# An attention layer: the first stage's buffers move into the attention's ring, and the first head's loads are issued before the first stage ends

## The edit

The ring, the penalty buffers, and the places of keys and queries are allocated ahead of the first stage (`Streams`), and the first stage's large buffers lie in them: `w_ada` in slots 2 and 3, `wq_loaded` in 4, `xin` in 5, `xm` in 6, `wk_loaded` and `v_out` in 7, `mask_in` in penalty slots 2 and 3, `pen` in 4 to 7. Values leave by one store a super-tile, issued by ScalarE, in runs of 128 elements (before: four stores, issued by SyncE, in runs of 32). In the last super-tile SyncE issues the first head's keys, queries and slots 0 and 1 before the third query projection's stores, and slots 2 and 3 and then the penalty's store after the last one. GpSimd masks slot 0 within the first stage. The waits for the last stores go from the end of the first stage into the attention: ahead of slot 4's load (penalty, `xm`), slot 7's (keys, queries, values), and ahead of the first writes of `probT`.

```diff
+class Streams:
+    EARLY = 2
+    ...
+class Stored:
+    def all_groups(self, eng):
+        for s in self.groups:
+            eng.wait_ge(s, 16 + NU * self.per_tile)
+        eng.wait_ge(self.values, 16 + NU * 16)
+    def first_values(self, eng):
+        eng.wait_ge(self.values, 16 + NS * 16)
 ...
-        w_ada = sb("w_ada", [P, DB, 2 * D])
+        w_ada = streams.ring[:, 2:4, :].rearrange("p a (c n) -> p (a c) n", n=2 * D)
-        xin = sb("xin", [P, QT, D])
+        xin = streams.ring[:, 5, :].rearrange("p (t n) -> p t n", n=D)
-        xm = sb("xm", [P, QT, D])
+        xm = streams.ring[:, 6, :].rearrange("p (t n) -> p t n", n=D)
-        pen = sb("pen", [P, QT, S], BF16)
+        pen = streams.penb[:, 4:8, :]
-        v_out = sb("v_out", [P, 4, D])
+        v_out = streams.ring[:, 7, :].rearrange("p (h t d) -> p h t d", h=H, t=QT)
-        STORES = 2 * 64 + 16
+        STORES = 2 * 64
+        PREFETCHED = Streams.EARLY + 2
 ...
+            pool.wait_ge(streams.bias_in[0], 16)
+            pool.wait_ge(streams.pen_in[0], 16)
+            nc.gpsimd.tensor_tensor(ring[:, 0, 0:POOL_MASKED], ring[:, 0, 0:POOL_MASKED], penb[:, 0, 0:POOL_MASKED], ALU.add).then_inc(streams.masked, 1)
 ...
+            def attention_tile(j):
+                sp.dma_start(streams.ring[:, j, :], side[0, j * P:(j + 1) * P, :]).then_inc(streams.bias_in[j], 16)
+                sp.dma_start(streams.penb[:, j, :], pen_scratch[0, :, j * S:(j + 1) * S]).then_inc(streams.pen_in[j], 16)
+            def attention_head():
+                sp.wait_ge(stored[0], 16 + NS * STORES)
+                sp.wait_ge(pen_stored, 16 + 16)
+                sp.dma_start(streams.keys[:, 0, :].bitcast(F32), of_head(k_rows, 0, 0)).then_inc(streams.k_in, 16)
+                sp.dma_start(streams.queries[:, 0, :].bitcast(F32), of_head(q_rows, 0, 0)[:, 0:TOK]).then_inc(streams.q_in[0], 16)
 ...
             def tile(u):
-                for g in range(NG):
+                for g in range(2 * DB):
                     if g == 6:
-                        sp.wait_ge(pen_ready, u * QT + QT)
-                        sp.dma_start(pen_scratch[...], pen[...]).then_inc(pen_stored, 16)
+                        if last_tile(u):
+                            attention_head()
+                            for j in range(Streams.EARLY):
+                                attention_tile(j)
+                        else:
+                            store_pen(u)
 ...
-                    else:
-                        sp.dma_start(v_heads[bass.ds(b * H, H), :, bass.ds((s * QT + i) * DH, DH)].rearrange("h p d -> p h d"),
-                                     v_out[:, i, :].rearrange("p (h d) -> p h d", h=H)).then_inc(stored[i], 16)
+                if not last_tile(u):
+                    store_xm(u + 1)
 ...
             tile(NU - 1)
-            for i in range(4):
-                sp.wait_ge(stored[i], 16 + NU * STORES)
-            sp.wait_ge(xm_stored, NU * 16)
-            sp.wait_ge(pen_stored, 16 + NU * 16)
+            sp.wait_ge(pen_ready, NU * QT)
+            sp.wait_ge(ada_used, 5)
+            for j in range(Streams.EARLY, PREFETCHED):
+                attention_tile(j)
+            store_pen(NU - 1)
 ...
+            def store_values(u):
+                b, s = u // NS, u % NS
+                act.wait_ge(proj_used, u * NG + NG + 4)
+                act.dma_start(v_heads[bass.ds(b * H, H), :, bass.ds(s * QT * DH, QT * DH)].rearrange("h p n -> p h n"),
+                              v_out.rearrange("p h t d -> p h (t d)")).then_inc(v_stored, 16)
 ...
                     copy_turned(u + 1)
+                store_values(u)
 ...
+        def after_first_stage(sp, j):
+            if j == PREFETCHED:
+                sp.wait_ge(stored.pen, 16 + NU * 16)
+                sp.wait_ge(stored.xm, NU * 16)
+            if j == R - 1:
+                stored.all_groups(sp)
```

More of the change, by code:

```diff
@@ L65, in chain, with __init__, of_head, phase_a @@
     return link
-def phase_a(nc, sem, x, timestep, mask, theta, phi, W_ada, b_ada, Wq, bq, Wk, bk, Wv, bv, freqs,
+class Streams:
+    EARLY = 2
+    def __init__(self, nc, sem, ctx):
+        with ExitStack() as rounded:
+            self.keys = rounded.enter_context(nc.sbuf_tensor("keys", [P, 2, S], F32R))
+            self.queries = rounded.enter_context(nc.sbuf_tensor("queries", [P, 2, TOK], F32R))
+        self.keys_again = ctx.enter_context(nc.sbuf_tensor("keys_again", [P, 2, S], F32))
+        self.queries_again = ctx.enter_context(nc.sbuf_tensor("queries_again", [P, 2, TOK], F32))
+        self.ring = ctx.enter_context(nc.sbuf_tensor("ring", [P, R, S], F32))
+        self.penb = ctx.enter_context(nc.sbuf_tensor("penb", [P, R, S], BF16))
+        self.bias_in = [sem(f"bias_in{i}") for i in range(R)]
+        self.pen_in = [sem(f"pen_in{i}") for i in range(R)]
+        self.k_in = sem("k_in")
+        self.q_in = [sem(f"q_in{i}") for i in range(2)]
+        self.masked = sem("masked")
+class Stored:
+    def __init__(self, groups, values, xm, pen, per_tile):
+        self.groups, self.values, self.xm, self.pen, self.per_tile = groups, values, xm, pen, per_tile
+    def all_groups(self, eng):
[4 more added lines that the diff above has]
+        eng.wait_ge(self.values, 16 + NS * 16)
+def of_head(rows, b, h):
+    group, member = b * DB + h // 4, h % 4
+    return rows[bass.ds(group, 1)].rearrange("o (r m) n -> (o m) r n", m=4)[bass.ds(member, 1)].rearrange("o r n -> (o r) n")
+PE_MASKED = 192
+POOL_MASKED = S - PE_MASKED
+def phase_a(nc, sem, streams, side, x, timestep, mask, theta, phi, W_ada, b_ada, Wq, bq, Wk, bk, Wv, bv, freqs,
             q_rows, k_rows, v_heads, xm_scratch, pen_scratch, ident, trig):
@@ L74, in sb @@
             return ctx.enter_context(nc.sbuf_tensor(name, shape, dt))
+        b_ada_all = sb("b_ada_all", [P, 2 * D])
+        emb_wide = sb("emb_wide", [P, 8, P])
         freq = sb("freq", [P, 2])
@@ L143, in phase_a @@
         stored = [sem(f"stored{i}") for i in range(4)]
+        v_stored = sem("v_stored")
         mask_ld = sem("mask_ld")
@@ L189, in _ @@
             sp.sem_inc(pen_stored, 16)
+            sp.sem_inc(v_stored, 16)
             for i in range(4):
@@ new lines, in attention_head, with store_pen @@
+            def attention_head():
[3 more added lines that the diff above has]
+                sp.dma_start(streams.queries[:, 0, :].bitcast(F32), of_head(q_rows, 0, 0)[:, 0:TOK]).then_inc(streams.q_in[0], 16)
+            def store_pen(u):
+                sp.wait_ge(pen_ready, u * QT + QT)
+                sp.dma_start(pen_scratch[bass.ds(u, 1)].rearrange("u p n -> (u p) n"),
+                             pen.rearrange("p t n -> p (t n)")).then_inc(pen_stored, 16)
@@ L198, in tile @@
             def tile(u):
                 b, s = u // NS, u % NS
-                for g in range(NG):
+                for g in range(2 * DB):
                     if g == 6:
-                        sp.wait_ge(pen_ready, u * QT + QT)
[L203 to L208, removed]
-                    else:
-                        sp.wait_ge(proj_used, u * NG + g + 5)
-                    i = g % 4
[L212 to L218, removed]
-                        sp.dma_start(v_heads[bass.ds(b * H, H), :, bass.ds((s * QT + i) * DH, DH)].rearrange("h p d -> p h d"),
-                                     v_out[:, i, :].rearrange("p (h d) -> p h d", h=H)).then_inc(stored[i], 16)
@@ new lines, in tile @@
+                        if last_tile(u):
[4 more added lines that the diff above has]
+                            store_pen(u)
+                    sp.wait_ge(staged, u * 2 * DB + g + 1)
+                    i = g % 4
+                    to = k_rows if g < DB else q_rows
+                    parts = (part_hi, part_lo, part_lo, part_hi) if g < DB else (part_hi, part_lo, part_hi, part_lo)
@@ L222, in _ @@
+                    for n, part in enumerate(parts):
+                        sp.dma_start(to[bass.ds(b * DB + i, 1), n * P:(n + 1) * P, bass.ds(s * TOK, TOK)].rearrange("o r n -> (o r) n"),
+                                     part[:, i, :].bitcast(F32)).then_inc(stored[i], 16)
+                if not last_tile(u):
+                    store_xm(u + 1)
             store_xm(0)
@@ L233, in load_x @@
             def load_x(u):
-                act.dma_start(xin[:], x[bass.ds(u, 1)].rearrange("u (t p) n -> p (u t) n", p=P)).then_inc(x_in, 16)
+                act.dma_start(xin, x[bass.ds(u, 1)].rearrange("u (t p) n -> p (u t) n", p=P)).then_inc(x_in, 16)
             def load_mask(u):
-                act.dma_start(mask_in[:], mask[bass.ds(u, 1)].rearrange("u (t p) n -> p (u t) n", p=P)).then_inc(mask_ld, 16)
+                act.dma_start(mask_in, mask[bass.ds(u, 1)].rearrange("u (t p) n -> p (u t) n", p=P)).then_inc(mask_ld, 16)
             def permute(w, loaded):
@@ L261, in penalty @@
                 nc.scalar.activation(pen[:, t, :], mask_in[:, t, :], ACT.Copy, scale=MASKED).then_inc(pen_ready, 1)
```

(73 more changed lines are left out.)

16 lines of the change are left out of this document (7 added, 9 removed).

## The program it belongs to

```python
emb = silu(sin_emb(timestep)) @ W_ada + b_ada          # B=2, S=2048, D=512, 16 heads of 32
scale, shift = split(emb[:, None, :], 2)
x = ln(src) * (1 + scale) + shift
q, k, v = heads(x @ Wq + bq), heads(x @ Wk + bk), heads(x @ Wv + bv)
scores = q / sqrt(32) @ k^T + attention_bias           # bias: [2, 16, 2048, 2048] f32
scores = where(src_mask, -inf, scores)
ctx = softmax(scores) @ v
x = x + ctx @ Wo + bo
h = ln(x) * g2 + beta2
y = x + gelu2(h @ W1 + b1) @ W2 + b2
out = rotate(y, theta, phi)                            # pairs of columns, angles per batch
```

## Baseline

| what | value |
| --- | --- |
| time, median of 3 runs | 3467.47 us (3467.09 to 3469.68) |
| the profiled execution's own time | 3466.98 us |
| its span in the profile | 3465.3 us |
| granted TensorE clock, mean | 0.993 |
| PE (TensorE) busy | 3400.5 us (98%) |
| DVE (VectorE) busy | 2464.9 us (71%) |
| ACT (ScalarE) busy | 1873.6 us (54%) |
| POOL (GpSimd) busy | 2121.7 us (61%) |
| moved by DMA | 913.80 MB, mean 264 GB/s |
| packets under 512 bytes | 93488 of 292942 |

### Profiler output for the unedited kernel

One profiled execution on the slowest core, in us unless ns is written; L12 is line 12 of the kernel. 1 busy time (PEld: TensorE's weight loads), 2 busy tenths in 40 slices (PEclk: granted clock), 3 DMA queues, 4 the chain that ended last, 5 costly groups with the idle time before them and its releaser, 6 DMA issues. The chain is left out here.

```text
span 3465.3 us, 60652 instructions
## 1 busy us (share of the span) xinstructions
PE 3400.5 (98%) x18230; PEld 1929.9 (56%) x18230; DVE 2464.9 (71%) x4130; ACT 1873.6 (54%) x2515; POOL 2121.7 (61%) x674
## 2 busy tenths in 40 slices
PE   7999799999999999999999999999899999999998
PEld 3444366666666666666666666666344444444443
DVE  5666599999999999999999999999434334343331
ACT  3222288888888888888888888888111111111010
POOL 0000499999899999899999999998303212221200
PEclk9999899999999999999999999999999999999999
DMA  8999999999999999999999999999823123122000
GB/s 293 338 339 340 355 371 342 349 349 353 394 346 350 348 344 351 400 345 348 351 348 347 394 351 350 348 344 314 238 46 85 43 49 79 42 65 62 12 12 13
DMA packets 292942, 913.80 MB, mean 264 GB/s; under 512 B 93488, under 2 KB 94000, under 8 KB 215600
## 3 DMA queue, kind: packets, MB, share of 16 engines
q1 hardware_dynamic: 243968, 818.77, 67.0%
q10 hardware_dynamic: 46384, 86.26, 7.1%
q0 software_dynamic: 2560, 8.39, 0.6%
HBM read 770.46 MB, written 142.87 MB: 264 GB/s over the span
## 5 line engine op out<-in xcount | busy, mean ns | idle before, releaser
L590 POOL TENSOR_TENSOR ring<-ring,penb 128x1856 f32<-128x1856 f32 x512 | 1904.5, 3755 | 502.1 <-DMA penb<-pen_scratch 417.6
L686 ACT ACTIVATE ring<-ring,low 128x2048 f32<-128x2048 f32 x512 | 1029.5, 2011 | 317.2 <-DVE low L655 317.2
L766 PEld LDWEIGHTS b_T<-ident,ring 128*128 128x128 f32 x8192 | 889.4, 141 | 431.2 <-DVE probT L639 428.8
L766 PE MATMUL b_T<-ident,ring 128*128 128x128 f32 x8192 | 1090.8, 276 | 3.9 <-DVE probT L639 3.9
L655 DVE CUSTOM_DVE_ANT_0 ring<-scores,ring 128x1024 f32<-128x1024 f32 x512 | 627.3, 1225 | 176.8 <-PE scores L732 153.0
L639 DVE COPY probT<-b_T 128x512 f32<-128x512 f32 x1024 | 703.6, 687 | 3.1 <-PE b_T L766 3.1
L655 DVE CUSTOM_DVE_ANT_0 ring<-scores,ring,low_part 128x1024 f32<-128x1024 f32 x512 | 653.1, 1276 | 0.4
L732 PE MATMUL scores<-keys,queries 128*128 (+1 forms) x2048 | 621.1, 424 | 21.1 <-DMA queries<-q_rows 16.8
L789 PE MATMUL bank_ctx<-probT,values 128*32 128x512 f32 x4096 | 545.3, 605 | 0.0
L696 ACT COPY probT<-b_T 128x512 f32<-128x512 f32 x1024 | 538.7, 576 | 0.9 <-PE b_T L766 0.9
L1118 ACT ACTIVATE keys_again<-scores,b_scaled 128x512 f32<-128x512 f32 x128 | 88.1, 688 | 732.5 <-PE scores L1342 732.4
(11 more groups left out here) (133 smaller groups left out, 1936.8 us busy)
## 6 DMA issues: line engine op xcount, KB each, us to landing
ring<-in_fside_Bx16xSxS SPq DMA_DIRECT2D x512, 1024.0 KB, 7.6
keys<-k_rows SPq DMA_DIRECT2D x64, 1024.0 KB, 8.5
values<-v_heads ACTq DMA_DIRECT2D x128, 256.0 KB, 6.6
queries<-q_rows SPq DMA_DIRECT2D x128, 256.0 KB, 8.0
ctx_scratch<-ctxp ACTq DMA_DIRECT2D x128, 256.0 KB, 6.7
penb<-ctx_scratch SPq DMA_DIRECT2D x120, 256.0 KB, 10.6
k_rows<-part_hi SPq DMA_DIRECT2D x64, 256.0 KB, 3.3
k_rows<-part_lo SPq DMA_DIRECT2D x64, 256.0 KB, 3.5
```

Of the source, the lines that this page charges most:

```text
L590: nc.gpsimd.tensor_tensor(ring[:, j, 0:POOL_MASKED], ring[:, j, 0:POOL_MASKED], penb[:, j, 0:POOL_MASKED], ALU.add).then_inc(masked, 1)
L686: nc.scalar.activation(ring[:, k, :], ring[:, k, :], ACT.Exp, bias=low[:, k:k + 1], scale=-1.0, accum_out=column(sums_all, trip, k)).then_ ...
L766: last = nc.tensor.transpose(turn_bank(slot, n)[:, c * P:(c + 1) * P], ring[:, slot, at:at + P], ident[:])
```

## Forecast, written ahead of the run

TensorE was taken to bound first stage and attention, with its idle between them on the path. 12 us from early loads plus 3 from the clock minus 2 for DMA backlog made 13 us: 3454 us, between 3447 and 3461.

## Measured

The edit hardly moved the run time (-0.16%).

| | before | after |
| --- | --- | --- |
| time, median of 22 runs each | 3468.16 us (3464.66 to 3470.77) | 3461.75 us (3458.96 to 3468.54) |
| the profiled execution's own time | 3466.98 us | 3459.60 us |
| its span | 3465.3 us | 3457.9 us |
| last value projection taken up by VectorE | 376.73 | 376.78 |
| TensorE's first scores | 393.47 | 378.99 |

The medians lie 6.4 us apart, where the prediction's sum was 13. The ratio is 0.9984, interval 0.9978 to 0.9989, which is 3.8 to 7.6 us. The first three rows are totals. The last three divide the difference: the first stage ends at the same time, TensorE's first scores come 14.5 us earlier (393.47 - 378.99), and eight tiles later 5.5 us of that are left (428.07 - 422.59). From there on TensorE is busy without a gap in both kernels until about 2400. So 9.0 us were given back between 379 and 423.

The account below looks back on a forecast made before the run.

Parts of the forecast that it names:

- the steady first stage gives nothing: First stage, steady part: TensorE is busy 40.00 of 40 us, so one value store with longer runs was given no gain.
- keys, queries and slot 0 land before the first stage ends: Passage to the attention: early loads land near 371, TensorE's 16.8 us idle shrinks to about 4 to 5 us, 12 us gained.
- a shorter idle would save 3 us of the low clock: Start of the attention: shorter idle shortens TensorE's low-clock stretch, up to 6 us of 11.91 busy us; 3 us counted.
- the backlog of DMA would take 2 us back: Attention's start: q stores, slots 2 and 3, penalty store queue until about 390, slots 4 to 7 wait; 2 us lost.
- the strongest rival: SyncE leaves the first stage only at 390, slots 4 to 7 come late, gain eaten: 3470 us; no separate chance given.

## Afterwards

### Why the prediction was right in direction and wrong in size

The main cause of the measured outcome: TensorE begins the attention 14.5 us earlier (378.99 instead of 393.47), because keys, queries and the first slots are loaded during the last projections and the barrier no longer waits for the last stores (VectorE restarts 1.6 us after its last value addition, 378.37 - 376.78, instead of 5.2 us); but 9.0 us of this are given back within eight tiles, because everything that the third to sixth tile need stands behind a DMA backlog that the early loads themselves make. They put 7.25 MB more (keys and queries 1.25, four slots and penalties 6) into the end of the first stage, and the DMA engines are full (share 1.0 and more) from 360 on. What is left is 5.5 us at the ninth tile and 6.4 us in the time.

- *That the steady first stage gives nothing* was right. The value store alone, put on the kernel before, took 3467.99 us against 3467.73 us: TensorE had 40.00 of 40 us busy before and after, though the DMA engines' busy share fell from 1.02 to 0.93 in the stretch from 50 to 90.
- *That keys, queries and slot 0 land before the first stage ends, and that the idle shrinks from 16.8 us to the barrier's 4 to 5, worth 12 us* was right and too careful: what is left as idle is 2.25 us, and the start moved by 14.5 us. GpSimd masks slot 0 at 371.63, where 371 was forecast for the loads' landing.
- *That a shorter idle would save 3 us of the low clock* was not borne out. The granted clock fell to the lower level, 1.2 GHz, within the same 5 us in both kernels (375 to 380: 0.89 before, 0.93 in the changed kernel; 380 to 385: 0.50 in both), although TensorE paused for 2.25 us only, and it was back at 2.4 GHz from 405 on instead of from 410. In the rows at 0.50 TensorE is busy 7.29 us before (380 to 405) and 7.07 us in the changed kernel (380 to 400), which then has 4.67 us more in 400 to 405 at 0.68, where the kernel before has 4.63 us in 405 to 410 at 0.88. So no less work ran at the low clock. What that cost in time of its own can't be read off, since waits surround TensorE's work there.
- *That the backlog of DMA would take 2 us back* is the step that failed. The mechanism was named (the queries' stores, slots 2 and 3 and the penalty store queued, slots 4 to 7 waiting for that store until about 390); but from the first tile to the ninth 9.0 us were given back, and not 2. The penalty store landed at 395.2, and slot 4 was masked at 402.9 to 406.6. The wait for the store is only part of that lateness: with the early loads spread and the penalty store issued earlier, slot 4's load went out 11.3 us sooner and the slot was masked only 2.8 us sooner than in the same kernel without the spread. And two further waits on the same backlog were overlooked: ScalarE's issue of the values' loads, held for 14.3 us behind its own value store, so that the first exponential began at 394.90; and the first copies into `probT` (the buffer of the turned exponentials), which wait for the last value store, 19.7 us from issue to landing where the same store without the early loads took 5.1 us. In the changed kernel this second wait is hidden behind the first: the store landed at 397.2, and the first copy, late by ScalarE's issue, began at 399.9.
- *That SyncE could be held by its full queue until 390 and take the gain away* was the strongest rival. It did not come: SyncE was through with the first stage's issues at 377.5. With the early loads spread it was held until 381.6, and TensorE started 4 us later.

No single one of these waits is the cause. With the values' loads moved to SyncE, TensorE's wait of 11.9 us for the exponential vanished and the kernel took 3461.14 us against 3461.75 us of the change: a wait of 9.5 us for the copy into `probT` stood in its place. With that wait confined to keys and queries as well, 3462.28 us: the wait was now for the second half's queries (5.8 us) and the mask of slot 4 (8.8 us). With the values' loads on SyncE, the `probT` wait kept and 2 MB of penalty loads left out, 3458.96 us; those 2.2 us less are not clear of noise. With the early loads spread over the last super-tile to use the DMA engines' spare time, but the `probT` wait kept, 3464.89 us, as TensorE started 4 us later and the value store now took 26.3 us to land. With loads spread and the `probT` wait confined, 3457.73 us against 3467.20 us of before, a gain of 9.5 us. That is how several releases of nearly equal lateness behave here: taking one away has hardly an effect until the last one is earlier too. What would give the rest of the 14.5 us is open: the kernel with the gain of 9.5 us starts TensorE 6.95 us after the last value addition and not 2.2 us, and no kernel was measured that has both the early start and the spread loads.

The sum as measured is 14.5 - 9.0 = 5.5 us, against 12 + 3 - 2 = 13 us as predicted. The range of 3447 to 3461 us was missed by 0.75 us only, which is within the scatter of the runs; the gain, half of what was forecast, is clear of it. By the ratio it is 0.16% (0.11% to 0.22%), where a gain of over 0.2% was given a chance of 0.88.

The Trainium skill, page "DMA: Bandwidth & Descriptors", section "Issuing engines are not separate DMA queues", says that DMAs started by different engines run on the same 16 DMA engines and interleave. The traces agree: with the values' loads on SyncE the last value store was alone on ScalarE's queue and yet took 20.7 us, beside SyncE's early loads, where the seven stores ahead of it took 5.1 to 5.2 us. The same section calls the time to start a DMA usually small relative to the DMA; ScalarE's 14.3 us for one issue of 256 KB are the other case, and the measurement decides here. That the gain of the medians (6.4 us) exceeds the lead at the ninth tile (5.5 us) lies within the interval of 3.8 to 7.6 us.

### What to carry to other kernels

Before loads are moved ahead of a stage's end, add up the bytes that are already queued there, and follow not the first consumer alone but the next handful: which stores must land before a buffer is reused, which engine must issue a DMA before it can compute, and which load stands behind a wait for a store. A prefetch into a saturated DMA system moves a wait; the gain is what the last of the parallel releases allows. If removing the wait that the trace names changes nothing, look for a second one that ends within a microsecond or two of it, and remove both.

### What the runs showed of the hardware

- An engine that issues a DMA can be held by it for long: 14.26 us for ScalarE's first load of values (256 KB) behind a 1 MB store in runs of 512 bytes that had not landed, while the DMA engines were full; 0.43 us each for the same two loads in the kernel before. ScalarE computed nothing meanwhile.
- A queue with little in it wasn't served faster for that: the last store of 1 MB on ScalarE's queue took 19.7 to 26.8 us to land in the six kernels with early loads on SyncE's queue, and 5.1 us in the one without; the seven earlier ones took 5.1 to 5.4 us.
- Stores in runs of 128 bytes occupied the DMA engines for longer at the same rate: in 50 to 90, with 342 GB/s both times, the share was 1.02 with four value stores a super-tile in runs of 128 bytes and 0.93 with one in runs of 512 bytes (which also went by ScalarE's queue).
- The granted clock of TensorE went down to 0.50 (1.2 GHz) before 380 (0.93 in 375 to 380, 0.50 from there to 400), although TensorE had work again after a pause of 2.25 us. In the kernel before, where the pause went on, it fell in the same 5 us (0.89).
